# A quantised attention layer's projection, requantising, second norm and feed-forward, whole or by batches of 256 tokens

## What was changed

For three of the four batches the turning, the projection and the reading of the product go into the loop over the heads (bank 7 of PSUM), and the requantising goes to GpSimd in three parts behind its power of two of a head. The second norm goes in groups of 4, 2 and 2 tiles; its gain and offset are now columns applied by ScalarE after the transpose, and VectorE rounds and clips the turned norm. Of the fourth batch VectorE does the requantising behind the heads. The Gelus and the first matrix go half by half (512 tokens), the rounded Gelu's middle step is stored in fp16, and the second matrix starts on a half when that half's six tiles are rounded; its bias is a TensorE product of a row of ones. ScalarE reads the second product and does one step of the last requantising. Three semaphore counts of later layers shift by one, since the shared norm isn't used in this layer any more.

```diff
...
+        rows = ctx.sb("q_rows", [P, 3, C])
...
+        pj = ctx.sb("q_pj", [P, NB, QT * C])
+        nf = ctx.sb("q_nf", [CH, 2, T])
+        hh = ctx.sb("q_hh", [P, 4, BANK], F16)
...
+        TURN = LAG + NH + 3
+        RING = (0, 1, 5, 6)
+        FF2 = 2 * FT
+        LN2 = ((0, 4), (4, 6), (6, 8))
...
+                def requantise(at, p, part):
+                    f = pj[:, p, :]
+                    if part == 0:
+                        pool.wait_ge(proj_read, p + 1)
+                        pool.tensor_scalar(f, f, 127.0, -128.0, ALU.min, ALU.max).then_inc(pool_steps, 1)
+                        pool.wait_ge(pool_steps, at + 1)
+                        pool.tensor_scalar(f, f, 1.0, MAGIC, ALU.mult, ALU.add).then_inc(pool_steps, 1)
+                    elif part == 1:
+                        pool.wait_ge(pool_steps, at + 2)
+                        pool.tensor_scalar(f, f, -MAGIC, sc[:, S_SV:S_SV + 1], ALU.add, ALU.mult).then_inc(pool_steps, 1)
+                        pool.wait_ge(pool_steps, at + 3)
+                        pool.tensor_tensor(f, f, batch(U, p), ALU.add).then_inc(pool_steps, 1)
+                    else:
+                        pool.wait_ge(pool_steps, at + 4)
+                        pool.tensor_scalar(f, f, rc[:, S_R1:S_R1 + 1], MAGIC, ALU.mult, ALU.add).then_inc(pool_steps, 1)
+                        pool.wait_ge(pool_steps, at + 5)
+                        pool.tensor_scalar(f, f, MAGIC + 127.0, MAGIC - 128.0, ALU.min, ALU.max).then_inc(pool_steps, 1)
+                        pool.wait_ge(pool_steps, at + 6)
+                def restore(b):
+                    pool.tensor_scalar(batch(U, b), pj[:, b, :], -MAGIC, sc[:, S_R1:S_R1 + 1], ALU.add, ALU.mult).then_inc(requant, 1)
...
                     if h % HG == HG - 1 and h < HEADS - NH:
                         pool.wait_ge(scores, h + 1)
                         take(h // NH + 1, h % NH // HG)
+                    if h >= TURN + 4 and h < TURN + 4 + 2 * NH and (h - TURN - 4) % NH < 3:
+                        b, part = divmod(h - TURN - 4, NH)
+                        requantise(6 * b, b, part)
+                        if part == 2:
+                            restore(b)
+                requantise(12, 2, 0)
+                requantise(12, 2, 1)
+                requantise(12, 2, 2)
+                restore(2)
...
+                def statistics(g):
+                    lo, hi = LN2[g]
+                    base = 2 * NT + 2 * lo
+                    if lo < 6:
+                        v.wait_ge(requant, hi // QT)
+                    for t in range(lo, hi):
+                        v.bn_stats(st[:, t, :], U[:, t, :]).then_inc(stats, 1)
+                    for t in range(lo, hi):
+                        v.wait_ge(stats, base + t - lo + 1)
+                        v.bn_aggr(mv[:, t, :], st[:, t, :]).then_inc(stats, 1)
+                    v.wait_ge(stats, 2 * NT + 2 * hi)
+                    v.tensor_scalar(sd[:, lo:hi], mv[:, lo:hi, 1], 1e-6, None, ALU.add).then_inc(var, 1)
+                def normalise(g):
+                    lo, hi = LN2[g]
+                    v.wait_ge(std, g + 3)
+                    step(v.reciprocal(rs[:, 0, lo:hi], sd[:, lo:hi]))
+                    for t in range(lo, hi):
+                        v.tensor_scalar(N[:, t, :], U[:, t, :], mv[:, t, 0:1], rs[:, 0, t:t + 1], ALU.subtract, ALU.mult).then_inc(normed, 1)
+                def read_projection(b):
+                    v.wait_ge(o_proj, b + 1)
+                    v.scalar_tensor_tensor(pj[:, b, :].rearrange("p (t c) -> p t c", c=C),
+                                           ps[:, 7, 0:QT * C].rearrange("p (t c) -> p t c", c=C), k(K_PROJ),
+                                           rows[:, 1, :].unsqueeze(1).broadcast_to([P, QT, C]), ALU.mult, ALU.add).then_inc(proj_read, 1)
+                def clip_norm(n):
+                    half, c = divmod(n, 2)
+                    at = slice((half - 2) * BANK, (half - 1) * BANK)
+                    v.wait_ge(centred, n + 1)
+                    v.tensor_scalar(nf[:, c, at], nf[:, c, at], MAGIC, MAGIC + 127.0, ALU.add, ALU.min).then_inc(n_part, 1)
+                    v.wait_ge(n_part, n + 1)
+                    v.tensor_scalar(nT[:, c, at], nf[:, c, at], MAGIC - 128.0, -MAGIC, ALU.max, ALU.add).then_inc(n_ready, 1)
...
+                    if n in (TURN + 3, TURN + 3 + NH, TURN + 5 + 2 * NH):
+                        read_projection((n - TURN - 3) // NH)
+                    if n == HEADS + 2:
+                        statistics(0)
+                    if n == HEADS + 4:
+                        normalise(0)
+                    if n == STEPS - 1:
+                        statistics(1)
+                normalise(1)
+                clip_norm(4)
+                clip_norm(5)
+                def requantise(p, unit, out_unit):
+                    f = pj[:, p, :]
+                    step(v.tensor_scalar(f, f, 127.0, -128.0, ALU.min, ALU.max))
+                    step(v.tensor_scalar(f, f, MAGIC, -MAGIC, ALU.add, ALU.add))
+                    step(v.scalar_tensor_tensor(f, f, s(unit), batch(U, p), ALU.mult, ALU.add))
+                    step(v.tensor_scalar(f, f, r(out_unit), 127.0, ALU.mult, ALU.min))
+                    step(v.tensor_scalar(f, f, -128.0, MAGIC, ALU.max, ALU.add))
+                    step(v.tensor_scalar(batch(U, p), f, -MAGIC, s(out_unit), ALU.add, ALU.mult))
+                read_projection(3)
+                v.wait_ge(proj_read, 4)
+                requantise(3, S_SV, S_R1)
+                statistics(2)
+                normalise(2)
+                def clipped_up(n):
+                    v.wait_ge(h_round, n + 1)
+                    if n >= 4:
+                        v.wait_ge(hq, n - 3)
+                    v.tensor_scalar(hh[:, n % 4, :], hf[:, n % 4, :], -MAGIC, 127.0, ALU.add, ALU.min).then_inc(h_clip, 1)
+                def whole(n):
+                    half, f = divmod(n, FT)
+                    v.wait_ge(h_clip, n + 1)
+                    v.tensor_scalar(hi[:, f, half * BANK:(half + 1) * BANK], hh[:, n % 4, :], -128.0, None, ALU.max).then_inc(hq, 1)
+                for n in range(FF2 + 2):
+                    if n < FF2:
+                        v.wait_ge(gelu, n + 1)
+                        v.tensor_scalar(hf[:, n % 4, :], hf[:, n % 4, :], r(S_ACT), MAGIC, ALU.mult, ALU.add).then_inc(h_round, 1)
+                    if 1 <= n <= FF2:
+                        clipped_up(n - 1)
+                    if n >= 2:
+                        whole(n - 2)
+                    if n == 3:
+                        clip_norm(6)
+                        clip_norm(7)
+                def add_down(p):
+                    f = pj[:, p, :]
+                    v.wait_ge(down_read, p + 1)
+                    step(v.tensor_scalar(f, f, 127.0, -128.0, ALU.min, ALU.max))
+                    step(v.tensor_scalar(f, f, MAGIC, -MAGIC, ALU.add, ALU.add))
+                    v.scalar_tensor_tensor(f, f, s(S_M2), batch(U, p), ALU.mult, ALU.add).then_inc(added, 1)
+                def add_stream(p):
+                    f = pj[:, p, :]
+                    v.wait_ge(rounded, p + 1)
+                    step(v.tensor_scalar(f, f, MAGIC + 127.0, MAGIC - 128.0, ALU.min, ALU.max))
+                    step(v.tensor_scalar(f, f, -MAGIC, s(S_R2), ALU.add, ALU.mult))
+                    step(v.tensor_tensor(batch(X, p), batch(X, p), f, ALU.add))
+                for p in range(NB + 1):
+                    if p < NB:
+                        add_down(p)
+                    if p >= 1:
+                        add_stream(p - 1)
...
+                def copy_turned(b):
+                    act.wait_ge(o_turned, b + 1)
+                    act.activation(OT[:, :, b * L:(b + 1) * L], ps[0:CH, 7, :].rearrange("p (c t) -> p c t", c=2), ACT.Copy).then_inc(oT_sb, 1)
+                def round_stream(p):
+                    act.wait_ge(added, p + 1)
+                    act.activation(pj[:, p, :], pj[:, p, :], ACT.Identity, scale=rc[:, S_R2:S_R2 + 1],
+                                   bias=kf[:, K_MAGIC:K_MAGIC + 1]).then_inc(rounded, 1)
+                def roots(g):
+                    lo, hi = LN2[g]
+                    act.wait_ge(var, g + 3)
+                    act.activation(sd[:, lo:hi], sd[:, lo:hi], ACT.Sqrt).then_inc(std, 1)
+                def recentre(n):
+                    half, c = divmod(n - 4, 2)
+                    act.wait_ge(turned_n, n + 1)
+                    act.activation(nf[:, c, half * BANK:(half + 1) * BANK], ps[0:CH, (5, 2)[half] + c, :], ACT.Identity, scale=cols[:, c, 2:3],
+                                   bias=cols[:, c, 3:4]).then_inc(centred, 1)
...
+                    if n in (TURN + 1, TURN + 1 + NH, TURN + 1 + 2 * NH):
+                        copy_turned((n - TURN - 1) // NH)
+                    if n == HEADS + 3:
+                        roots(0)
+                roots(1)
+                act.wait_ge(scaled2, 1)
+                recentre(4)
```

(185 more changed lines are left out.)

## The program it belongs to

```python
x_norm = fq(layernorm(x, g1, beta1), s_n1)
qkv = fq(einsum('bnc,dc->bnd', x_norm, fq(w_qkv, s_wqkv)) + b_qkv, s_qkv)
...
attn = fq(einsum('bhnd,bhmd->bhnm', q, k) * ATTN_SCALE, s_attn)
attn = int_softmax(attn, s_attn)
x_attn = einsum('bhnm,bhmd->bhnd', attn, v)
...
x_attn = fq(einsum('bnc,dc->bnd', x_attn, fq(w_proj, s_wproj)) + b_proj, s_sv)
x = fq(x + x_attn, s_r1)
x_norm = fq(layernorm(x, g2, beta2), s_n2)
h = einsum('bnc,dc->bnd', x_norm, fq(w_fc1, s_wfc1)) + b_fc1
h = fq(gelu(h), s_act)
h = fq(einsum('bnd,cd->bnc', h, fq(w_fc2, s_wfc2)) + b_fc2, s_m2)
x = fq(x + h, s_r2)
```

## The kernel as it stood

| what | value |
|---|---|
| median of 3 runs | 1109.13 us (1108.31 to 1113.07) |
| the profiled execution | 1103.81 us, span 1102.0 us |
| TensorE busy | 854.1 us (78%) |
| VectorE busy | 812.6 us (74%) |
| ScalarE busy | 601.2 us (55%) |
| GpSimd busy | 340.8 us (31%) |

### Profiler output for the unedited kernel

How to read it: one execution, slowest core, us unless ns; L and a number is a source line. 1 busy time by engine, 2 the same in 40 slices (tenths; PEclk the granted TensorE clock), 3 DMA queues, 4 the chain that set the end, 5 groups by cost and what they waited for, 6 DMA issues and landing times. The chain is left out here.

```text
span 1102.0 us, 17488 instructions
## 1 busy us (share of the span) xinstructions
PE 854.1 (78%) x6037; PEld 577.9 (52%) x6037; DVE 812.6 (74%) x1738; ACT 601.2 (55%) x1012; POOL 340.8 (31%) x335
## 2 busy tenths in 40 slices
PE   8779999985989656667772455899999938668991
PEld 3333333333579622223352244799888825557991
DVE  6589999994674389999957875688888557583763
ACT  2755454421466467889971353577776227255760
POOL 0016666644056312222200006122222430024335
PEclk8889999997999865555556768899999969969995
DMA  8086666603000000000000073599996447102653
GB/s 263 34 214 169 167 168 160 153 19 86 1 1 2 20 1 0 1 1 1 1 1 0 1 211 107 149 266 258 263 260 178 133 121 199 53 23 88 210 204 89
DMA packets 61591, 117.78 MB, mean 107 GB/s; under 512 B 10240, under 2 KB 37312, under 8 KB 61504
## 3 DMA queue, kind: packets, MB, share of 16 engines
q1 hardware_dynamic: 58432, 110.38, 36.6%
q0 software_dynamic: 3072, 6.30, 1.9%
HBM read 90.99 MB, written 16.81 MB: 98 GB/s over the span
## 5 line engine op out<-in xcount | busy, mean ns | idle before, releaser
L459 POOL TENSOR_TENSOR hC<-hs,Cb 128x1024 f32<-128x1024 f32 x47 | 110.9, 2359 | 125.0 <-DVE hs L498 125.0
L498 DVE TENSOR_TENSOR_SCAN hs<-ps_l,dBu 128x1024 f32<-128x1024 f32 x48 | 110.0, 2291 | 2.8 <-ACT ps_l L590 1.2
L658 PE MATMUL ps_l<-hC,selT 128*96 128x512 f32 x192 | 93.2, 609 | 1.5 <-POOL hC L459 1.5
L590 ACT ACTIVATE ps_l<-d_sp,Am 128x1020 f32<-128x1020 f32 x48 | 53.5, 1115 | 71.5 <-DVE hs L498 71.3
L643 PE MATMUL ps_l<-du,sel 96*128 96x512 f32 x192 | 90.5, 593 | 1.4 <-DVE dBu L491 1.4
L1905 POOL CAST m_h_hi<-m_h 128x512 f16<-128x512 f32 x54 | 49.1, 910 | 136.6 <-DVE m_h L1982 136.6
L1993 DVE TENSOR_TENSOR m_h_lo<-m_h,m_h_hi 128x512 f16<-128x512 f32 x62 | 42.8, 692 | 35.3 <-POOL m_h_hi L1905 33.3
L2311 PE MATMUL ps_m<-m_wd_hi,m_h_hi 128*128 128x192 f16 x248 | 63.1, 255 | 6.4 <-issue 3.6
L1213 POOL TENSOR_SCALAR q_e<-q_qi 128x512 int16<-128x512 f16 x48 | 30.0, 625 | 119.1 <-ACT q_qi L1480 60.5
L1585 PE MATMUL ps_l<-q_xi,identh 128*128 128x512 f16 x48 | 28.6, 595 | 49.0 <-DVE q_ex L1340 28.1
L2198 ACT ACTIVATE m_act<-ps_m 128x512 f32<-128x512 f32 x62 | 36.8, 593 | 51.8 <-PE ps_m L2293 51.6
(11 more groups left out here) (548 smaller groups left out, 2799.8 us busy)
## 6 DMA issues: line engine op xcount, KB each, us to landing
d_sp<-scan_d SPq DMA_DIRECT2D x48, 512.0 KB, 4.6
m_sta<-in_m_ua SPq DMA_DIRECT2D x25, 512.0 KB, 4.3
m_stb<-in_m_ub SPq DMA_DIRECT2D x50, 256.0 KB, 5.8
m_std<-in_m_dn SPq DMA_DIRECT2D x25, 384.0 KB, 6.7
gw_dn_in<-gw_dn SPq DMA_DIRECT2D x10, 576.0 KB, 3.3
scratch_x<-zero SPq DMA_DIRECT2D x1, 4416.0 KB, 20.5
m_xg<-scratch_x SPq DMA_DIRECT2D x23, 192.0 KB, 6.5
scratch_y<-m_o SPq DMA_DIRECT2D x23, 192.0 KB, 6.5
```

The costliest lines, as they stand in the source:

```text
L459: pool.tensor_tensor(hC[:, n % 2, :], hs[:, n % 2, :], Cb[:, which(n), :], ALU.mult).then_inc(weighted, 1)
L498: v.tensor_tensor_scan(hs[:, n % 2, ::step], dA(n)[:, ::step], dBu[:, n % 2, ::step], 0.0, ALU.mult, ALU.add).then_inc(scanned, 1)
L590: act.activation(dst[:, :, o:o + L - 1], d_sp[:, n % NSP, :].rearrange("p (b t) -> p b t", t=L)[:, :, o:o + L - 1], ACT.Exp, scale=Am[:, c ...
L658: mm = pe.matmul(ps[0:DI, 6 + half, :], selT[:, n % NG, :], hC[:, n % 2, half * BANK:(half + 1) * BANK], start=(n == STEPS), stop=(m == ST ...
```

## Forecast, written ahead of the run

It took ScalarE to bound the heads, with a serial one-engine stretch of 66.3 us behind them. From 1109 us, 22 saved behind the heads and 4 added in heads and drain gave 1091 us, range 1083 to 1100.

## Measured

The kernel needs nearly the same time, 0.45% less.

Over 20 runs of each kernel the changed one takes 1105.94 us (median; 1099.16 to 1114.74), the one before 1112.7 us (1104.21 to 1118.23): ratio 0.9955, 95% interval 0.9936 to 0.9975. By the ratio that is 5 us less, 2.8 to 7.1 by its interval, where 18 were forecast; the two medians alone stand 6.8 us apart, which lies within it.

What follows compares the result with a forecast made beforehand.

Steps and rivals of the forecast that it cites:

- The serial chain: Behind the heads, last batch only: copy, turn, quarter projection, requantising, statistics and normalising, from about 574 to 587 us.
- all 66.3 us behind the old last sums: Old kernel, copy of last sums (570.17) to residual stream written (636.4): one engine works at a time.
- A batch's projection: TensorE's projection of one batch: a quarter of the old 7.72 us, put at 1.9 us each.
- The Gelus: After the chain: still set by VectorE's three passes, about 14 us plus 1.5 for the second half's norm, ending at 603.
- The tail: Behind the Gelus: downward products overlap, VectorE still owes some 11 us for four batches, ending at 614.5 against 636.4.
- The heads and their drain: Added cost of two or three batches' projections, transposes, copies and GpSimd's passes: 2 to 6 us, say 4.
- the contention that was feared: Heads: GpSimd's f32 passes hold up VectorE and exponents, 0.6 us in each of 48 heads, 29 us; slower 0.03.

## Review

### Why the forecast was right in kind and wrong in size

**The serial chain: right, with one term too small.** The forecast took 13 us from the end of GpSimd's passes over the third batch (574 us) to the first Gelu (587 us), with one batch in place of four. It took 13.9 us (580.88 to 594.80); from the copy of the last sums to the first Gelu it took 11.37 us, against 36.14 before: 24.8 us saved. The forecast read all 66.3 us behind the old last sums as one engine at a time; that holds for the requantising and the norm, but in the old Gelus TensorE was busy 7.06, ScalarE 8.90 and VectorE 12.98 of 14.0 us. A batch's projection, put at 1.9 us as a quarter of the 7.72 us before, took 2.93 us: the granted clock was 0.50 in it, and 0.70 in the 7.72 us.

**The Gelus: the step that failed.** The forecast said that the Gelus stay set by VectorE's three passes, 14 us and 1.5 more for the second half's norm. They took 23.43 us, while VectorE was busy for 13.2. What set them was TensorE's program order: two batches of the second matrix, each about 3.9 us long, stood ahead of the last two products of the first matrix, and ScalarE waited 4.52 and 4.09 us for those. With all products of the first matrix issued first and nothing else altered, the stretch took 15.37 us, and the layer, counted from the first head's row maximum to its last write, was 9.3 us shorter than in the changed kernel (1095.82 us for the whole, 0.9863 of the time before). There VectorE is busy for 11.77 of the last 11.91 us of the stretch, so it does set the Gelus once the order allows it. That the size is then met to 0.2 us is in part luck: the last of the three passes takes 0.28 us where it took 0.42 before, and VectorE is idle for 2.3 us of the stretch, 1.0 before. The forecast put the second matrix down as overlapped, and an overlapped instruction still holds its engine's queue.

**The clock and the bias product: not in the sum.** The forecast had no term for either. In the changed kernel TensorE's granted clock is 0.50 from the first Gelu to the last write; before it was 0.74 in the Gelus and 0.71 behind them. The bias, which VectorE had added in its reading pass, had become an f32 TensorE product of 1.00 us for each of eight tiles. With the bias in bf16 the layer took 5.1 us less, but with the order also mended the same edit gave only 0.6 us: a price that matters mainly while the order makes TensorE the bottleneck. With the products of the first matrix in one run of 4.87 us the clock went from 0.50 to 1.00, and six products from 1.14 to 0.67 us. The Trainium skill ("TensorE: Matmul & The Clock Gate", section "Part 1: The HAM clock gate (the "warmup" mystery)") says that the clock has two levels and follows how busy the array has lately been. The trace agrees in part: the two levels are there, but with the bias in bf16 and the old order TensorE was busy for 7.11 of 7.20 us by its records and the clock stayed at 0.50.

**The tail: close.** Forecast 11.5 us from the last rounded Gelu to the last write, set by some 11 us of VectorE's passes. It took 13.13 us, with VectorE busy for 10.28 us and waiting for TensorE's products; with the order mended it took 11.47 us, and with the bf16 bias alone 10.93 us.

**The heads and their drain: too cheap.** Forecast 2 to 6 us, say 4. The heads alone lost 6.45 us. The forecast called ScalarE their bound, though VectorE was the busier of the two in the row that it read (124.47 against 117.59 of 130 us). With GpSimd's requantising passes over two batches left out of the heads, 1.7 us came back, so the contention that was feared is real and small. Of the rest, 0.8 us came with more constants to prepare on VectorE, and 3.9 us lie in the heads in which a batch is projected: there ScalarE waits up to 1.47 us for the next head's scores, which stand behind a projection of 2.91 us in TensorE's queue. That is the queue of the Gelus again, read from the rows and not isolated by a run. A pair of VectorE's passes takes 1.16 us in the head where GpSimd's requantising starts, and 0.82 us in the same head without it (the last row):

```profile
506.67 0.62 POOL L1245 TENSOR_SCALAR q_e<-q_qi 128x512 int16<-128x512 f16 x1 [2.31 <-ACT q_qi L1588]
506.79 1.16 DVE L1401 TENSOR_SCALAR q_xi<-q_lt,q_nm,q_kf 128x256 f16<-128x256 f16 x2
...
507.37 0.51 POOL L1214 TENSOR_SCALAR q_pj<-q_pj 128x384 f32<-128x384 f32 x1
```

```profile
507.11 0.82 DVE L1402 TENSOR_SCALAR q_xi<-q_lt,q_nm,q_kf 128x256 f16<-128x256 f16 x2
```

The Trainium skill ("SBUF — State Buffer", section "SBUF: two separate sides") says that GpSimd and some of VectorE's forms take one pair of ports in turn, whole instructions at a time. That fits these rows; the run without the passes gives the price of the passes here, 1.7 us in 25 heads. Between the last head's maximum and the copy of the last sums another 6.64 us went: 3.6 us until TensorE's last sums were there, the third batch's projection having run among them, and 3.1 us more until the copy, which stands behind the root of the second norm. Most of that was in the forecast's chain: GpSimd's seven passes over the third batch ended at 580.9 us, where 574 and some 4 us of delay were forecast.

**The main cause of the small gain** is TensorE's order, which held up the Gelus; the cost in the heads comes next. The batches saved 27.8 us, 24.8 ahead of the first Gelu and 3.0 behind the last one. Of that, 9.5 us went into the Gelu stretch, 8.1 of them through TensorE's order, as the run with the order changed shows (9.3 us back in the layer). And 13.1 us went into the heads and their drain (the time from the last head's maximum to the copy of the last sums), of which the forecast had foreseen all but about 3 us. What is left is 5.2 us in the layer and 0.9955 of the time. The 12.8 us that the forecast missed are 7.4 in the Gelus, 2.9 up to the end of GpSimd's passes, 1.6 in the tail and 0.9 in the chain.

### What to carry to other kernels

An engine's queue is part of the critical path: ahead of a product that somebody waits for, put only work that is shorter than the wait it fills, and reckon it with its extra products and at the clock that this stretch will have. When work is moved into a loop that two engines already fill, price every engine's share; here four engines had something to do for each batch, and two batches cost 5.6 us. Read a change of 0.5% from its own stage: the spans of two single executions pointed the other way.

### What was not expected of the hardware

The order of the same products changed their length, in both pairs of runs that differ by it. With the second matrix's batches between them, TensorE stayed at 0.50 from the first Gelu to the last write, also with the cheaper bias, where it was busy for 7.11 of 7.20 us (604.0 to 611.2 us). With all products of the first matrix issued first, the twelve instructions of its second half ran without a pause, the clock rose to 1.00 at 607.4 us and stayed there for the second matrix. That is an estimated 6 of the 9.3 us that this order gave: four batches of 4.0 us from 607.58 us on and the 5.0 us that the changed kernel needs behind its last product would have ended at 628.6 us, in place of 622.56. The f32 product of one row of ones with 192 columns took 1.00 us at 0.50 and 0.59 us at 1.00, nearly as long as six bf16 products of full depth (1.14 and 0.67 us).
